# Attention scores in PSUM: three plus three banks shared one by one, against two pairs for the maxima and two fixed banks for the exponentials

### Which function is being tuned?

```python
# layer 3 cross-attention, in full; B=4, 256 queries, 512 keys, 16 heads of 8
def _L3_xattn_ref(values, keys, queries, Wv, Wk, Wq, Wo, bo):
    ...
    v = (values @ Wv.T).reshape(N, -1, H, D)
    k = (keys @ Wk.T).reshape(N, -1, H, D)
    q = (queries @ Wq.T).reshape(N, -1, H, D)
    energy = jnp.einsum('nqhd,nkhd->nhqk', q, k)
    attn = jax.nn.softmax(energy / jnp.sqrt(jnp.float32(E)), axis=3)
    out = jnp.einsum('nhql,nlhd->nqhd', attn, v).reshape(N, -1, H * D)
    return out @ Wo.T + bo
...
    x = _layernorm(x + _L0_attn_ref(x, L0_attn_mask, ...), axis=-1)
...
    x = _layernorm(x + _L1_attn_ref(x, L1_attn_Wq, ...), axis=-1)
...
    x = _layernorm(x + _L2_attn_ref(x, L2_attn_Wq, ...), axis=-1)
...
    x = _layernorm(x + _L3_xattn_ref(ctx_1024, ctx_1024, x, ...), axis=-1)
...
```

### Which lines change?

The rotation over three banks goes. The `scores` matmuls of a unit now share a pair of banks, 0 and 1 in even units, 2 and 3 in odd ones; they wait once per unit, for the maxima of two units back, they signal once, after the last of a unit's matmuls, and VectorE takes the maxima of both heads with one TENSOR_REDUCE over 1024 elements per partition in place of two over 512. The `scoresT` matmuls have two banks in place of three: head 0 of every unit writes bank 4, head 1 bank 5, and each waits for the exponential of the same head of the unit before. ScalarE's work is the same.

```diff
@@ -252,10 +252,6 @@
 
         return (b * self.G + g) * self.U + u
 
-    def bank(self, b, g, u, i):
-
-        return (2 * self.pair(b, g, u) + i) % 3
-
     def quad(self, u):
 
         return u // 2, STRIPS // 2 * (u % 2), STRIPS // 2 * (1 - u % 2)
@@ -319,43 +315,44 @@
 
     ps = chip.ps
 
-    def scores_free(t, u, i):
+    def scores_free(t, u):
         b, g = h.group(t)
-        n = 2 * h.pair(b, g, u) + i
-        if i == 0 and u == 0 and g == 0 and b % PAIR == 0:
+        n = h.pair(b, g, u)
+        if u == 0 and g == 0 and b % PAIR == 0:
             eng.wait_ge(*h.heads_in[b // PAIR].of(0))
-        if n >= 3:
-            eng.wait_ge(*h.maxed.of(n - 3))
+        if n >= 2:
+            eng.wait_ge(*h.maxed.of(n - 2))
 
     def scoresT_free(t, u, i):
         b, g = h.group(t)
         n = 2 * h.pair(b, g, u) + i
         if i == 0 and u == 0 and g % 2 == 0:
             eng.wait_ge(*h.shift_in.of(b * h.GP + g // 2))
-        if n >= 3:
-            eng.wait_ge(*h.exped.of(n - 3))
+        if n >= 2:
+            eng.wait_ge(*h.exped.of(n - 2))
 
     def masks(slot, u):
         if h.here(slot):
+            scores_free(slot, u)
             for i in range(2):
-                scores_free(slot, u, i)
-                nc.tensor.matmul(ps[:, h.bank(*h.group(slot), u, i), :], chip.ident_b[:, :],
+                nc.tensor.matmul(ps[:, 2 * (h.pair(*h.group(slot), u) % 2) + i, :], chip.ident_b[:, :],
                                  mask[0].rearrange("p t k -> p (t k)"), start=True, stop=False)
         if h.here(slot - LAG):
             for i in range(2):
                 scoresT_free(slot - LAG, u, i)
-                nc.tensor.matmul(ps[:, 3 + h.bank(*h.group(slot - LAG), u, i), :], chip.ident_b[:, :], mask[1].rearrange("p t k -> p (t k)"), start=True, stop=False)
+                nc.tensor.matmul(ps[:, 4 + i, :], chip.ident_b[:, :], mask[1].rearrange("p t k -> p (t k)"), start=True, stop=False)
 
     def scores(t, u, i, p):
         (b, g), (j, _, s0) = h.group(t), h.quad(u)
-        s, bank = s0 + i, h.bank(b, g, u, i)
-        if p == 0 and mask is None:
-            scores_free(t, u, i)
+        n, s = h.pair(b, g, u), s0 + i
+        bank = 2 * (n % 2) + i
+        if (i, p) == (0, 0) and mask is None:
+            scores_free(t, u)
         qt, key = (p, 0) if h.J == 1 else (j, p * S)
         strip = slice(STRIP * s, STRIP * s + STRIP)
         out = nc.tensor.matmul(ps[:, bank, p * S:(p + 1) * S], h.q[strip, g, b, qt * P:(qt + 1) * P], h.k[strip, g, b, key:key + S],
                                start=mask is None, stop=mask is None or p == 1, tile_position=(STRIP * s, 0))
-        if p == 1:
+        if (i, p) == (1, 1):
             out.then_inc(*h.scored.one())
 
     def scoresT(t, u, i, p):
@@ -365,7 +362,7 @@
             scoresT_free(t, u, i)
         kt = 2 * j + p
         strip = slice(STRIP * s, STRIP * s + STRIP)
-        out = nc.tensor.matmul(ps[:, 3 + h.bank(b, g, u, i), p * S:(p + 1) * S], h.k[strip, g, b, kt * P:(kt + 1) * P], h.q[strip, g, b, :],
+        out = nc.tensor.matmul(ps[:, 4 + i, p * S:(p + 1) * S], h.k[strip, g, b, kt * P:(kt + 1) * P], h.q[strip, g, b, :],
                                start=mask is None, stop=mask is None or p == 1, tile_position=(STRIP * s, 0))
         if p == 1:
             out.then_inc(*h.scoredT.one())
@@ -387,7 +384,7 @@
             last.then_inc(*h.summed.one())
 
     def shift(b, m):
-        eng.wait_ge(*h.maxed.of(2 * h.pair(b, 2 * m + 1, h.last) + 1))
+        eng.wait_ge(*h.maxed.of(h.pair(b, 2 * m + 1, h.last)))
         for qt in range(QT):
             last = nc.tensor.transpose(ps[0:2 * STRIPS, MISC, qt * P:(qt + 1) * P], h.nm[:, b, m, qt, :], chip.ident[:, :])
         last.then_inc(*h.turned.one())
@@ -444,7 +441,7 @@
                     eng.wait_ge(*h.scoredT.of(n))
                     if (u, i) == (0, 0) and t >= 2:
                         eng.wait_ge(*h.summed.of(t - 2))
-                    nc.scalar.activation(h.e[:, t % 2, s0 + i, j, :], ps[:, 3 + h.bank(b, g, u, i), :], ACT.Exp).then_inc(*h.exped.one())
+                    nc.scalar.activation(h.e[:, t % 2, s0 + i, j, :], ps[:, 4 + i, :], ACT.Exp).then_inc(*h.exped.one())
             t = slot - LAG - 1
             if u == h.last and h.here(t):
                 b, g = h.group(t)
@@ -464,15 +461,15 @@
 
     def maxima(t, u):
         (b, g), (j, _, s0) = h.group(t), h.quad(u)
-        for i in range(2):
-            bank = h.bank(b, g, u, i)
-            eng.wait_ge(*h.scored.of(2 * h.pair(b, g, u) + i))
-            dst = h.nm[:, b, g // 2, :, :].rearrange("p t (s w) -> p w s t", w=2)[:, g % 2, s0 + i, :]
-            if h.J == 1:
-                src = ps[:, bank, :].rearrange("p (t k) -> p t k", t=QT)
-            else:
-                src, dst = ps[:, bank, :], dst[:, j:j + 1]
-            nc.vector.tensor_reduce(dst, src, AX.X, ALU.max, negate=True).then_inc(*h.maxed.one())
+        n = h.pair(b, g, u)
+        bank = 2 * (n % 2)
+        eng.wait_ge(*h.scored.of(n))
+        dst = h.nm[:, b, g // 2, :, :].rearrange("p t (s w) -> p w s t", w=2)[:, g % 2, s0:s0 + 2, :]
+        if h.J == 1:
+            src = ps[:, bank:bank + 2, :].rearrange("p i (t k) -> p i t k", t=QT)
+        else:
+            src, dst = ps[:, bank:bank + 2, :], dst[:, :, j]
+        nc.vector.tensor_reduce(dst, src, AX.X, ALU.max, negate=True).then_inc(*h.maxed.one())
 
     def shift(b, m):
         n = b * h.GP + m
```

### What does the profiler show before the change?

The page is one execution under the profiler, slowest core; times in us unless marked ns, Lnnn a source line. Parts: engine busy times, 40 slices in busy tenths (PEclk is TensorE's granted clock), DMA queues, the critical chain, the costliest instruction groups (busy, mean ns, idle before and its releaser), DMA issues. The chain is left out here.

```text
span 2927.8 us, 46853 instructions
## 1 busy us (share of the span) xinstructions
PE 2501.2 (85%) x15949; PEld 1457.8 (50%) x16001; DVE 1642.7 (56%) x3979; ACT 1219.6 (42%) x3200; POOL 1027.8 (35%) x891
## 2 busy tenths in 40 slices
PE   4979987589768999998999999999587997698898
PEld 2446662145434555555555555555345444354343
DVE  4545543367247777777777777775364213373333
ACT  1424440145115666666666666665151110164121
POOL 2010000101128777777777777775100000100000
PEclk8989995599569999999999999999796895798899
DMA  2100000000010000000000000000000010100000
GB/s 62 31 7 1 1 1 0 7 10 3 1 48 1 12 13 15 23 8 13 19 16 13 12 16 24 8 8 1 15 2 0 29 29 0 22 2 23 22 32 18
DMA packets 42268, 41.73 MB, mean 14 GB/s; under 512 B 6906, under 2 KB 31135, under 8 KB 42031
## 3 DMA queue, kind: packets, MB, share of 16 engines
q1 hardware_dynamic: 42030, 38.69, 5.0%
HBM read 33.10 MB, written 0.52 MB: 11 GB/s over the span
## 5 line engine op out<-in xcount | busy, mean ns | idle before, releaser
L2881 POOL TENSOR_TENSOR l1fb_p<-l1fb_p,l1fb_rden 128x640 f32<-128x640 f32 x192 | 240.4, 1252 | 263.8 <-DVE l1fb_rden L2948 263.8
L2873 POOL TENSOR_TENSOR l1fb_rinv<-l1fb_ssq,neghalf 128x8 f32<-128x8 f32 x192 | 315.1, 1641 | 8.9 <-DVE l1fb_ssq L2938 8.7
L3077 PE MATMUL ps<-l1fb_wqkv,l1fb_xs 128*128 128x512 f32 x576 | 299.8, 630 | 8.1 <-DVE l1fb_xs L2904 4.3
L3033 ACT ACTIVATE l1fb_p<-ps,l1fb_shift 128x128 f32<-128x128 f32 (+1 forms) x768 | 282.1, 392 | 0.3
L2943 DVE TENSOR_REDUCE l1fb_shift<-ps 128x4 f32<-128x640 f32 x192 | 157.9, 823 | 111.7 <-PE ps L3107 110.2
L2875 POOL TENSOR_TENSOR l1fb_qk<-l1fb_qk,l1fb_rinv 128x512 f32<-128x512 f32 x192 | 202.4, 1054 | 15.0
L3014 ACT ACTIVATE l1fb_sq<-ps 128x512 f32<-128x512 f32 x192 | 114.8, 598 | 177.6 <-PE ps L3077 167.1
L3033 ACT ACTIVATION_READ_ACCUMULATOR l1fb_p<-ps,l1fb_shift 128x1 f32 x768 | 168.6, 220 | 0.0
L3093 PE MATMUL ps<-ident,l1fb_qk 128*128 128x128 f32 x768 | 128.3, 291 | 34.1 <-DVE l1fb_attT L2957 26.4
L3107 PE MATMUL ps<-l1fb_kT,l1fb_qT 64*128 64x128 f32 (+1 forms) x1536 | 148.2, 312 | 0.0
L2931 DVE TENSOR_TENSOR l1fb_r<-ps,l1fb_turn_tab 128x256 f32<-128x256 f32 x384 | 143.0, 414 | 0.0
(11 more groups left out here) (708 smaller groups left out, 5523.4 us busy)
## 6 DMA issues: line engine op xcount, KB each, us to landing
l1fb_wqkv<-in_L_ffn_Wqkv SPq DMA_DIRECT2D x24, 256.0 KB, 2.7
l3f_w<-in_L_ffn_W SPq DMA_DIRECT2D x21, 256.0 KB, 3.2
l2f_w<-in_L_ffn_W SPq DMA_DIRECT2D x16, 256.0 KB, 3.1
l1fb_wqkv<-in_L_ffn_Wqkv SPq DMA_DIRECT2D x6, 512.0 KB, 3.9
l1fb_wo<-in_L_ffn_Wo SPq DMA_DIRECT2D x6, 512.0 KB, 4.1
l1fb_w<-in_L_ffn_W SPq DMA_DIRECT2D x6, 341.0 KB, 2.9
l3x_k<-l3x_k SPq DMA_DIRECT2D x8, 128.0 KB
l1fb_w<-in_L_ffn_W SPq DMA_DIRECT2D x6, 128.0 KB
```

Of the source, the lines that this page charges most:

```text
L2873: nc.gpsimd.tensor_tensor(w.rinv[:, u, :], w.ssq[:, u, :], chip.neghalf[:, 0:8], ALU.pow).then_inc(*w.unit_norm.end(f"rinv{u}"))
L2881: nc.gpsimd.tensor_tensor(p, p, w.rden[:, c, :, :].rearrange("p j q -> p (j q)").unsqueeze(2).to_broadcast([P, 2 * QT, SEEN]), ALU.mult)\
L3033: last = nc.scalar.activation(w.p[:, c % 4, j, q, 0:hi - lo], ps[:, SCORE_BANK(c) + j, lo:hi], ACT.Exp, bias=w.shift[:, c, j, q:q + 1], ac ...
L3077: nc.tensor.matmul(ps[:, PROJ_BANK(u), :], w.xs[:, x.odd, q * P:(q + 1) * P], w.wqkv[:, col:col + 512], start=True, stop=True)\
```

### How fast was the old version?

| | |
|---|---|
| median of 3 runs | 2930.72 us (2929.65 to 2939.64) |
| the profiled execution | 2929.65 us, its span 2927.8 us |
| PE busy | 2501.2 us (85% of the span) |
| DVE busy | 1642.7 us (56%) |
| ACT busy | 1219.6 us (42%) |
| POOL busy | 1027.8 us (35%) |
| TensorE's mean granted clock | 0.895 of full speed |

### Faster or slower?

Run time went up by 0.52%.

The changed kernel takes 2945.81 us (median of 18 runs), the kernel before 2932.78 us (median of 18 runs of its own). The medians are 13.0 us apart. The ratio is 1.0052, with a 95% interval of 1.0029 to 1.0076, which is about 15 us; it compares fast runs only, and one of the 18 runs of the changed kernel, at 2981.96 us, was a slow one. The profiled execution has a span of 2945.1 us, against 2927.8.

A forecast was written before the change was run, and what follows sets the result against it. The prediction took TensorE and ScalarE handing banks to each other as the steady bound. Steady parts +34 us and first slots -10 us summed to +24 us; it forecast 2952 us, range 2922 to 2976.

The forecast's parts named there:

- slower by over 0.5%: Whole kernel: the outcome that the changed kernel's time rises by more than 0.5%, given a chance of 0.62.
- a loss in the steady part: Steady units of l3x, l2a and l1a: the second head waits for the previous unit's second exponential, 34 us more.
- a gain in the first slots: First slots: the second filler's wait for the previous unit's first reduce goes, about 0.6 us a unit, about 10 us back.
- Its account of what the kernel before waits for: Steady part, three banks: the next unit's second head waits only for the first exponential, pitch 1.64 and 1.94 us in turn.
- The pitch of l3x: Steady l3x after the change: about 2.05 us from one wait for the second exponential to the next, 0.24 us more per unit.
- VectorE's own saving: Maxima on VectorE: one fixed cost saved per pair of reduces, off the path, so nothing in the sum.

### Why was the prediction right in its direction, and wrong in one of its steps?

The prediction said 2952 us, about 20 us more than before, in a range of 2922 to 2976. Measured were 2945.81 us, 13 us more by the medians and about 15 us by the ratio of 1.0052 (1.0029 to 1.0076). It named "slower by over 0.5%" as the likeliest outcome; the ratio lies just above that line and its interval on both sides of it. Its form, a loss in the steady part less a gain in the first slots, was right. Its sum was +34 - 10 = +24 us, and the profiled executions show +30.9 - 17.2 = +13.7 us in the same four parts. Both errors made the forecast too high, so they did not cancel. It took 2952 where its sum gives 2955, without a reason. Its account of what the kernel before waits for was wrong. That did not reach the number, which is luck: the pitch before, 1.79 us, was read from the trace and not worked out from the account. In what follows, the pitch is the time from one unit's pair of exponentials to the next, and a plain unit is one with no other work between.

**The main cause of the loss: two banks in place of three for the transposed scores.** Done alone, this part of the change gave 2959.47 us against 2932.57 us of the kernel before beside it, a ratio of 1.0111 (1.0071 to 1.0151), and lengthened the four stretches between first and last exponential by 32.5 us. In the changed kernel they grew by 30.9 us. With two banks, the transposed scores of a unit's second head (head 1) must wait for the second exponential of the unit before. In the trace of the changed kernel that exponential ends at 2611.43 us and the waiting matmul starts at 2611.49, while TensorE was free for the unit at 2611.22. With exponentials of 32 columns in place of 512 the pitch of the plain units in l3x fell from 1.90 and 2.03 us to 1.64 us, and the four stretches together from 442.2 to 396.3 us. The Trainium skill, page "Perfetto Trace Analysis", section "Optimization Strategy", says that the same gap, repeated over a stretch on the engine that should be saturated, can mean that there is not enough SBUF or PSUM for the next tile. This case agrees as to the cause, by the repeated 1.90 and 2.03 us that came with the bank taken away, but little of it shows as a gap: TensorE was 129.79 of 132.10 us busy in the changed kernel's l3x stretch.

**The step that failed: with three banks, the prediction said, the second head of the next unit waits only for the first exponential.** In the kernel before there are two waits for head 1 of a unit, one of its transposed scores for ScalarE and one of its scores for VectorE, and the second is the later. The first exponential ends 1.16 + 0.60 = 1.76 us after the start of a unit, the first reduce 1.20 + 0.69 = 1.89 us after it. The trace of the kernel before has both: in a unit that starts at 2601.45 us head 1's transposed scores start at 2601.62, after the exponential, and its scores at 2601.76, after the reduce. The second lag, 0.31 us, is that of the pitch (1.94 - 1.64 = 0.30 us); the first, 0.17 us, is too short for it. With the exponentials cut to 32 columns the kernel before kept its pitch of 1.64 and 1.93 us, and with 0.34 us more ahead of the first reduce the pitch rose to 1.87 and 2.04 us and the kernel to 2960.93 us, in one run. The profile's list of waits named ScalarE for the weight loads of the transposed scores, and VectorE hardly at all, because a wait inside a unit isn't idle time while matmuls of other strips still run: TensorE was 75.00 of 75.00 us busy in a steady window of l3x. The change thus takes one wait away (VectorE's, by the fourth bank) and puts a longer one in its place (ScalarE's).

**The size of the loss.** Forecast were 0.24 us per unit for l3x and l2a, 0.17 us for l1a, none for l0a, 34 us in all. Measured were 11.7 / 64 = 0.18 us in l3x, 8.3 / 32 = 0.26 in l2a, 9.9 / 64 = 0.15 in l1a and 1.0 / 32 = 0.03 in l0a, 30.9 us in all. The pitch of l3x had been taken as about 2.05 us in every stalled unit, and every second one is 1.90. Part of the 0.26 us in l2a is the clock, granted at 0.95 on average over its stretch, against 1.00 before. With the two banks alone the clock was 1.00 there and the stretch 65.5 us in place of 68.0, so by my estimate 2.5 of the 8.3 us are clock, and 0.18 us per unit is left, as in l3x.

**The gain of the first slots was taken too small.** Forecast were 10 us, measured 17.2 us, of which 13.7 us are l3x (44.9 to 31.2 us). The mechanism was right: with four banks and separate reduces, without the merged reduce, the first slots of l3x took 31.3 us as well, so it is the fourth bank that gives the gain. At full clock a plain unit went from 2.23 to 1.59 us, as forecast (0.6 us). What the sum left out is the granted clock. In the kernel before TensorE's clock fell to 0.50, that is 1.2 GHz, in the later part of this stretch, and there a unit takes 3.39 us in place of 2.23; about five such units are 5.8 us, an estimate from these rows. The other 11.4 us are near the 10 us forecast. The changed kernel stayed at full clock in that part. The Trainium skill, page "TensorE: Matmul & The Clock Gate", section "What's actually happening", says that the throttled state is the default and activity releases it. The start of the part fits that: the mean clock was 0.59 with TensorE 3.02 of 17 us busy (2500 to 2517), and 1.00 from 2522 on. The late drop fits less well: TensorE was 8.63 of 10 us busy as the clock fell (2537.4 to 2547.4), and 16.27 of 17.00 us busy while it stayed at 0.50 (2545 to 2562). The drop goes with the three score banks: the traces of all four kernels that have them, and no added matmuls, show a mean clock of 0.77 in these first slots, and the three with four score banks 0.95, with TensorE 31.15 us of 31.20 busy in the changed one. The kernel before with matmuls that nobody needs in these gaps had no such drop either, but a later rise at the start, and needed 44.7 us, nearly the 44.9 us of before. So the cause of the drop is not shown.

**The merged reduce was judged rightly.** The prediction put VectorE's own saving at nothing. It is 1.29 - 1.225 = 0.065 us per unit, off the path. The kernel with four banks and separate reduces took 2941.76 us (ratio to the kernel before 1.0044, 1.0016 to 1.0072), not to be told from the changed one (1.0052, 1.0029 to 1.0076).

### What carries over to other kernels?

Where a fixed number of banks is shared between two readers, work out for each how long after the start of a unit its bank comes free, and compare each with the time at which TensorE wants it; the latest of them sets the pitch, and a bank moved from one reader to the other only swaps the waits. Here, counted from the start of a unit that nothing held up, head 1 of the next unit could start after 1.20 + 0.69 + 0.06 = 1.95 us with three banks each, when VectorE was through, and after 1.16 + 1.08 + 0.06 = 2.30 us with four and two, when ScalarE was; TensorE itself was free after 1.64 us. Don't leave a wait out because the list of idle times doesn't show it: make the same test in the kernel before too, since it was the shortened exponentials there, not those in the changed kernel, that showed the account to be wrong.

### What did the runs show of the hardware?

- A wait in the middle of matmuls on several strips was invisible as idle time, but cost throughput: in the kernel before TensorE was 75.00 of 75.00 us busy in l3x while the pitch of plain units was 1.79 us on average, 0.15 us above the 1.64 us that the changed kernel reached with short exponentials.
- From the end of a ScalarE or VectorE instruction to the start of the matmul that waited for it there were 0.05 or 0.06 us in the five places read in l3x's steady part (2611.43 to 2611.49 and 2601.57 to 2601.62 behind ScalarE; 2601.70 to 2601.76, 2597.93 to 2597.99 and 2602.46 to 2602.52 behind VectorE).
- In the first slots of l3x of the kernel before a unit took 2.23 us at full clock and 3.39 us at half, a factor of 1.52 and not 2: the eight records of the scores went from 1.13 to 2.08 us, but VectorE's pair of reduces took 1.29 us at both.
- In l3x's first slots the granted clock was low at the end in the kernel before (0.50 from 2547.4 to 2557.4) and low at the start in the kernel with more fillers (0.51 from 2527 to 2537), with nearly the same length of the stretch, 44.9 and 44.7 us.
- Nearly always busy did not mean full clock: in four traces of kernels with three score banks TensorE ran 17 us at 0.50 with 16.27 or 16.28 us of them busy.
